# A two-layer attention and expert kernel: three first loads instead of four, and the partner rows by lane exchange

## The chip, the cores and the metric

The kernel runs on the 8 cores of one Trainium2 chip, without any traffic between them: each core takes 4 of the 32 sequences. The metric is the device time of the slowest core in microseconds (us).

## The reference

Each of 32 sequences has 128 rows of 128 numbers, x, and as many context rows. Two layers are computed on them.

```
x = x + attention0(layernorm(x), ctx, ctx)   # 16 heads of 8, rotation, softmax, output product
x = x + experts(layernorm(x))                # 8 experts, the best 2 per row, 128 -> 256 -> 128, relu
x = x + attention1(layernorm(x), ctx, ctx)   # as above with biases and a causal window of 64
x = x + ffn(layernorm(x))                    # ternary weights, rows rounded to 8 bits, gelu, 128 -> 512 -> 128
```

The rotation turns pairs of features of queries and keys by an angle that depends on the row: `r = a*cos + partner(a)*sin'`, where the partner of feature e is e^1 in layer 0 and e^4 in layer 1, and sin' carries the sign. All heads have the same table of 8 features.

## The kernel before

A *unit* is one sequence in one layer: units 0 to 3 are layer 0, units 4 to 7 layer 1. Everything lies in SBUF once it is loaded. Features stand on the 128 partitions for queries and keys, so a partner is another partition. The kernel gets it by projecting twice: with the weights and with the weights' columns swapped (`wk0`, `wq0`, `wk1`, `wq1` hold both, 256 columns). `project_k` and `project_q` (L645 to L677) write both halves to a PSUM bank; `rotate_k` and `rotate_q` (VectorE, L1210 and L1231) multiply both by the table in one operation of 256 columns for each sequence; `rotated_k` and `rotated_q` (L1219, L1236) add the halves. In layer 1 ScalarE first adds the biases, one operation a half (`bias_k` L1018, `bias_q` L1028), and GpSimd rotates the keys (`rotate_k1` L504, `rotated_k1` L513).

The scores of 4 heads at a time are one product of a 32-row strip of Q with keys that are masked for each head: `K4`, 128 x 512, made by ScalarE in 4 operations for units 0 and 1 (`mask_keys_act`, L1010) and by GpSimd in one for the others (`mask_keys`, L485). `scores` (L725) fills two pairs of banks, `maxima` (L1242) takes each head's maximum from them, `max_high` and `max_low` (L1254, L1260) split it in two bf16 numbers, `turn_max` (L738) turns them. `turned_products` (L757) and `turned_shift` (L768) make the transposed scores less their maximum, `exps` (L1051) their exponentials, `weighted` (L787) the weighted values; then come denominators, division, output product and residual. The experts' products are L876 and L891.

The order is written out by hand, one list for each engine (the last lines of each engine's part), and semaphores tie the lists together. PSUM's eight banks are given out in `BANKS`; a bank's next use waits until its last one is read (`held_before`).

Inputs come as *packs*, 128 rows each, in one transfer each. SyncE issues a, c, d, f, g, i and three bias rows (L422 to L425), ScalarE b, q, e, j, h (L979). The first unit needs four: a (x0 and the identity), b (its context and the keys' weights), c (table and masks), q (queries' weights). Until they are there TensorE runs matmuls on ones (`keep_warm`, L612). VectorE clears the values of layer 0 (L1164), GpSimd those of layer 1 (L453). The start of TensorE's list:

```
keep_warm(9, "xn", 0); project_k(0); keep_warm(1, "xn", 0); turn_xn(0); keep_warm(2, "q", 0); project_q(0)
keep_warm(2, "xn", 2); project_k(1); keep_warm(2, "xn", 2); scores(0); turn_xn(1); project_k(2); turn_xn(2)
```

Of the kernel before, what the change touches and what calls it, by code (L numbers as in the profile page):

```python
# [5 lines left out]
F32 = mybir.dt.float32  # L6
# [41 lines left out]
KEYS_ON_ACT = (0, 1)  # L48

# [50 lines left out]
    "j": (("wk1", 2 * D), ("wq1", 2 * D), ("wv1", D), ("rope1", 2 * 128), ("mask", ROWS * 2 * 64), ("bq", 2), ("bk", 2),  # L100
# [5 lines left out]
def build(nc, t, out):  # L106
    ctx = ExitStack()
    with ctx:
# [20 lines left out]
        wq, wk, wv = [split("wq0", 2), split("wq1", 2)], [split("wk0", 2), split("wk1", 2)], [packed("wv0"), packed("wv1")]  # L129
        rope = [split("rope0", 2), split("rope1", 2)]  # L130
# [113 lines left out]
        v_zeroed = sem("v_zeroed")  # L244
        pick_ready = sem("pick_ready")
# [21 lines left out]
        q_biased = sem("q_biased")  # L267
        q_ready = sem("q_ready")
        q4_ready = sem("q4_ready")
        k_ps = sem("k_ps")  # L270
        k_turning = sem("k_turning")
        k1_turning = sem("k1_turning")
        k1_ready = sem("k1_ready")
        k_biased = sem("k_biased")
        k_ready = sem("k_ready")
# [157 lines left out]
        def _(pool):  # L433
# [10 lines left out]
            def constants(i):  # L444
# [10 lines left out]
            def spread_pick():  # L455
                if unseen(pool, loaded["c"], 16):
                    pool.wait_ge(loaded["c"], 16)
# [18 lines left out]
            def mask_keys(u):  # L476

                L, s = sequence(u)
                if unseen(pool, loaded["c"], 16):
                    pool.wait_ge(loaded["c"], 16)  # L480
# [7 lines left out]

            def mask_queries(u):
                if unseen(pool, loaded["c"], 16):  # L490
                    pool.wait_ge(loaded["c"], 16)
# [96 lines left out]
            inverse_std(0, 0); constants(4); norm_eps(0, 1); inverse_std(0, 1); norm_eps(0, 2); inverse_std(0, 2)  # L588
# [14 lines left out]
        def _(pe):  # L603
# [36 lines left out]
            def project_k(j):  # L640
# [6 lines left out]
                if first + n > 2:  # L647
                    if unseen(pe, loaded["e"], 16):
                        pe.wait_ge(loaded["e"], 16)
# [5 lines left out]
                for i in range(2):  # L655
                    at = bank("k", j)[:, i * n * 128:(i + 1) * n * 128]
                    for b in range(n):
                        mm = pe.matmul(at[:, b * 128:(b + 1) * 128], wk[L][:, i, :], ctxT[first + b], start=True,  # L658
# [3 lines left out]
            def project_q(u):  # L662
                L, _ = sequence(u)
                if u == 0:
                    if unseen(pe, loaded["q"], 16):
                        pe.wait_ge(loaded["q"], 16)
# [7 lines left out]
                for i in range(2):  # L674
                    mm = pe.matmul(bank("q", u)[:, i * 128:(i + 1) * 128], wq[L][:, i, :], xnT[u % 2][:, :],  # L675
# [3 lines left out]
            def project_v(L):  # L679
                for p in "bde":  # L680
# [15 lines left out]
            def scores(u):  # L696
# [4 lines left out]
                if u in KEYS_ON_ACT:  # L701
                    if unseen(pe, k4_on_act, KEYS_ON_ACT.index(u) + 1):
                        pe.wait_ge(k4_on_act, KEYS_ON_ACT.index(u) + 1)
                else:
# [8 lines left out]
                if L == 1:  # L713
                    if unseen(pe, loaded["j"], 16):
                        pe.wait_ge(loaded["j"], 16)
                    if unseen(pe, loaded["d"], 16):
                        pe.wait_ge(loaded["d"], 16)
# [862 lines left out]
```

## Time and profile before

| what | us |
|---|---|
| median of 3 runs | 110.79 (110.54 to 111.46) |
| the profiled execution | 110.94 |
| its span, core 2, the longest | 108.8 |
| spans of the eight cores | 107.9 to 108.8 |
| busy in the span: TensorE, VectorE | 98.2, 72.1 |
| busy in the span: ScalarE, GpSimd | 60.1, 51.2 |

The span runs from the first instruction to the last; the profiled execution took 2.1 us more than it. A matrix product of 128 x 128 float32 numbers leaves two records, so the 4 records of `project_q(0)` are its two products. Times in the timeline are from the span's start, and an entry can stand for several instructions of one line. PE is TensorE, DVE VectorE, ACT ScalarE, POOL GpSimd, SP SyncE; SPq and ACTq are the issues of loads on their queues. L12 is line 12 of the kernel before.

### The profile page before, as it was taken

The numbers are of one execution on the slowest core, as the hardware profiler recorded it, in microseconds if no ns is written. First come the engines' busy times: TensorE is split into PE (matmuls) and PEld (weight loads), VectorE is DVE, ScalarE is ACT, GpSimd is POOL, SyncE is SP. The second block draws the span as 40 slices with busy tenths as digits, with TensorE's granted clock in tenths as the row PEclk, the third lists the DMA queues.
The fourth block names the chain that finished last, engine by engine and source line by source line (L and its number), as shares of the span: only waits on it lengthen the run. The fifth ranks groups of instructions, "written<-read, shape, count | busy, mean of one in ns | idle before, by whom it ended". The sixth has DMA issues, their size and how long they took to land.

```text
span 108.8 us, 2897 instructions; the slowest of 8 cores (107.9 to 108.8 us)
## 1 busy us (share of the span) xinstructions
PE 98.2 (90%) x1092; PEld 69.2 (64%) x1092; DVE 72.1 (66%) x245; ACT 60.1 (55%) x149; POOL 51.2 (47%) x101
## 2 busy tenths in 40 slices
PE   6999794989999999999999999999799899888860
PEld 2365662575777999989999959594446457431540
DVE  5328998866751605459563779998957408998850
ACT  5041627282599492263665834280586577799950
POOL 8602867008440373959750749903997007190000
PEclk9999999999999999999999999999999999999999
DMA  3998999400000000000000000000000000000012
GB/s 76 178 280 275 322 320 298 109 3 6 0 0 0 6 6 0 0 0 6 0 0 0 0 6 0 3 0 0 6 0 6 0 6 0 3 0 0 0 30 73
DMA packets 2606, 5.49 MB, mean 50 GB/s; under 512 B 288, under 2 KB 1824, under 8 KB 2336
## 3 DMA queue, kind: packets, MB, share of 16 engines
q1 hardware_dynamic: 1872, 2.88, 9.5%
q10 hardware_dynamic: 720, 2.43, 7.5%
q8 instruction: 9, 0.15, 0.5%
q14 instruction: 5, 0.04, 0.1%
HBM read 5.04 MB, written 0.26 MB: 49 GB/s over the span
## 4 chain that ended last, share of the span: by engine, by line
PE 49%; DVE 21%; issue 9%; POOL 9%; ACT 5%; DMA 4%; DVEq 0%; POOLq 0%; ACTq 0%
PE PS L876 12%; PE PS L891 11%; DVE nmax L1242 6%; PE PS L725 4%; PE PS L787 4%; DMA pack_b<-in_pack_b 4%; PE PS L757 3%; POOL Qmasked L496 3%; PE PS L658 2%; ACT P L1051 2%; PE PS L675 2%; DVE absmax L1428 2%; DVE stats L1177 1%; POOL fw1q L543 1%; PE PS L862 1%
## 5 line engine op out<-in xcount | busy, mean ns | idle before, releaser
L1242 DVE TENSOR_REDUCE nmax<-PS 128x8 f32<-128x1024 f32 x16 | 19.1, 1217 | 3.9 <-PE PS L725 3.8
L1092 ACT ACTIVATE hid<-PS,pack_f 128x128 f32<-128x128 f32 (+1 forms) x48 | 16.5, 404 | 8.6 <-PE PS L876 8.4
L1051 ACT ACTIVATE P<-PS 128x1024 f32<-128x1024 f32 x16 | 15.9, 1029 | 5.4 <-PE PS L768 5.4
L876 PE MATMUL PS<-xgT,pack_g 128*128 128x128 f32 (+1 forms) x96 | 16.8, 312 | 0.0
L891 PE MATMUL PS<-pack_h,hid 128*128 128x128 f32 x128 | 16.7, 276 | 0.0
L464 POOL TENSOR_SCALAR var_eps<-moments 128x1 f32<-128x1 f32 x16 | 3.6, 227 | 27.4 <-DVE moments L1182 27.2
L891 PEld LDWEIGHTS PS<-pack_h,hid 128*128 128x128 f32 x128 | 15.6, 192 | 0.2
L876 PEld LDWEIGHTS PS<-xgT,pack_g 128*128 128x128 f32 x96 | 13.8, 191 | 0.8
L725 PE MATMUL PS<-Kmasked,Q 32*128 32x512 f32 x64 | 9.1, 639 | 1.9 <-DVE nmax L1242 1.5
L473 POOL TENSOR_TENSOR rstd<-var_eps,minus_half 128x1 f32<-128x1 f32 x16 | 9.0, 568 | 0.6
L757 PE MATMUL PS<-Qmasked,K 32*128 32x512 f32 x64 | 9.0, 633 | 0.1
L496 POOL TENSOR_TENSOR Qmasked<-Q,pack_c 128x512 f32<-128x512 f32 x8 | 8.2, 1038 | 1.0 <-DVE Q L1236 1.0
L787 PE MATMUL PS<-P,V 128*32 128x128 f32 x256 | 8.4, 276 | 0.0
L994 ACT COPY xnT<-PS 128x128 f32<-128x128 f32 x8 | 2.1, 265 | 10.7 <-PE PS L623 10.6
L612 PE MATMUL PS<-warm 128*128 128x512 bf16 x16 | 6.5, 540 | 1.0 <-POOL warm L437 1.0
L787 PEld LDWEIGHTS PS<-P,V 128*32 128x32 f32 x256 | 6.4, 109 | 1.1 <-issue 0.3
L1349 DVE SCALAR_TENSOR_TENSOR pack_e<-PS,comb,pack_e 128x128 f32<-128x128 f32 x16 | 5.5, 346 | 2.1 <-PE PS L891 1.8
L485 POOL TENSOR_TENSOR Kmasked<-K,pack_c 128x512 f32<-128x512 f32 x6 | 6.2, 1038 | 0.4 <-DVE K L1219 0.4
L504 POOL TENSOR_TENSOR ktmp<-kbias,pack_j 128x512 f32<-128x512 f32 x2 | 2.5, 1271 | 6.5 <-ACT kbias L1018 6.5
L1349 DVE SCALAR_TENSOR_TENSOR pack_a<-PS,comb,pack_a 128x128 f32<-128x128 f32 x8 | 2.8, 345 | 4.1 <-PE PS L891 4.0
L768 PEld LDWEIGHTS PS<-mT,pick 32*128 32x128 bf16 x128 | 2.8, 93 | 4.3 <-issue 4.3
L1060 ACT COPY oT<-PS 128x256 f32<-128x256 f32 x8 | 3.0, 376 | 3.9 <-PE PS L787 3.9
(175 smaller groups left out, 192.9 us busy)
## 6 DMA issues: line engine op xcount, KB each, us to landing
pack_g<-in_pack_g SPq DMA_DIRECT2D x1, 1024.0 KB, 13.1
pack_h<-in_pack_h ACTq DMA_DIRECT2D x1, 1024.0 KB, 16.5
pack_j<-in_pack_j ACTq DMA_DIRECT2D x1, 706.5 KB, 12.6
pack_i<-in_pack_i SPq DMA_DIRECT2D x1, 512.0 KB, 16.6
pack_e<-in_pack_e ACTq DMA_DIRECT2D x1, 320.0 KB, 7.1
fb<-in_fb SPq DMA_DIRECT2D x1, 256.0 KB, 16.3
out_x<-yout SPq DMA_DIRECT2D x4, 64.0 KB, 2.2
pack_f<-in_pack_f SPq DMA_DIRECT2D x1, 212.0 KB, 7.1
```

Source lines behind the costliest of these rows:

```text
L473: pool.tensor_tensor(rstd[:, ln, s:s + 1], var_eps[:, ln, s:s + 1], minus_half[:, :], ALU.pow).then_inc(rstd_ready[ln], 1)
L496: pool.tensor_tensor(Q4[u % 4][:, :, :], Q[u][:, :].unsqueeze(1).broadcast_to([128, PER_ROW, 128]), hmask.unsqueeze(2).broadcast_to([128, ...
L612: pe.matmul(bank(*use)[:, 0:512], warm[:, :], warm[:, :].unsqueeze(1).broadcast_to([128, 4, 128]), start=True, stop=True)
L725: mm = pe.matmul(into[r], Q[u][row_group(r), :], K4[u][row_group(r), :, :], start=(L == 0), stop=True, skip_group_check=True)
L757: pe.matmul(into[r], K[L][row_group(r), s, :], Q4[u % 4][row_group(r), :, :], start=(L == 0), stop=False, skip_group_check=True)
L787: mm = pe.matmul(bank("o", u)[32 * i:32 * i + 32, 128 * p:128 * p + 128], V[L][:, s, first:first + 32], P[u % 4][:, h, :], start=(a == 0), ...
L876: mm = pe.matmul(bank("hid", g, e)[:, c * n * 128:(c + 1) * n * 128], w1[:, e, c * 128:(c + 1) * 128], xgT[g][:, :, :], start=True, stop=T ...
L891: mm = pe.matmul(bank("y", g, e)[:, b * 128:(b + 1) * 128], hid[expert(g, e) % HID_BUFFERS][:, c, b, :], w2[:, e, c, :], start=(c == 0), s ...
L1051: act.activation(P[u % 4][:, 8 * p:8 * p + 8, :], bank("turned", u, p).rearrange("p (h q) -> p h q", h=8), ACT.Exp).then_inc(exp_ready, 1)
L1092: act.activation(hid[expert(g, e) % HID_BUFFERS][:, c, 0:n, :], bank("hid", g, e)[:, c * n * 128:(c + 1) * n * 128].rearrange("p (b q) -> ...
L1242: dve.tensor_reduce(nmax[:, u, 8 * p:8 * p + 8], bank("max", u, p).rearrange("p (h k) -> p h k", h=8), AX.X, ALU.max, negate=True).then_in ...
L1349: dve.scalar_tensor_tensor(x, bank("y", g, e)[:, b * 128:(b + 1) * 128], comb[:, first + b, e:e + 1], x, ALU.mult, ALU.add).then_inc(m_y_a ...
```

## The change

Layer 0. The packs of the first unit are a (x0, identity, masks), r and b (ctx0, `wk0`, `wq0`, one copy each). Pack r is the rotation table once for each distinct feature and quadrant: 32 rows of 256 numbers, which ScalarE's queue loads to every fourth partition of a tile that VectorE has cleared; a VectorE lane exchange (`stream_shuffle`, within groups of 32 partitions) spreads them to all 128 (`spread_angles`). The first keys and the first queries are projected once; VectorE multiplies the one half by both tables, exchanges the lanes of the second product (`partner_k`, `partner_q`) and subtracts, as the sine has the other sign at the partner. The swapped weights for the other units of layer 0 come with packs d (keys) and v (queries). The old e is split in e (x2, x3, the bf16 identity; SyncE) and v (ctx2, ctx3, `wv0`; ScalarE). SyncE's order is a, d, e, f, g, i; ScalarE's r, b, v, j, h.

Layer 1. All keys, and the queries of units 4 and 5, are projected and biased once; a lane exchange on VectorE makes the partner half (`partner_k1`, `partner_q1`) ahead of the product with the table.

Others. Two of the four masks of unit 0's keys go from ScalarE to GpSimd (`mask_half`). The zeros of layer 1's values are a ScalarE copy for three sequences of four. TensorE has two warming matmuls fewer.

```diff
+HALF_ON_ACT = PER_ROW // 2
+PARTNER = [lane ^ 1 for lane in range(32)]
+FAR_PARTNER = [lane ^ (DH // 2) for lane in range(32)]
+EXCHANGED = (0, 4, 5)
+APART = 32 // DH
+SAME_ANGLE = [APART * (lane % DH) for lane in range(32)]
 PACKS = {
-    "a": (("x0", D), ("ident", 128)),
-    "b": (("ctx0", S), ("wk0", 2 * D)),
-    "c": (("rope0", 2 * 128), ("hmask", PER_ROW), ("pick", PER_ROW)),
-    "q": (("wq0", 2 * D),),
-    "d": (("x1", D), ("ctx1", S), ("identb", 64)),
-    "e": (("x2", D), ("x3", D), ("ctx2", S), ("ctx3", S), ("wv0", D)),
+    "a": (("x0", D), ("ident", 128), ("hmask", PER_ROW), ("pick", PER_ROW)),
+    "r": (("angles", 2 * 128),),
+    "b": (("ctx0", S), ("wk0", D), ("wq0", D)),
+    "d": (("x1", D), ("ctx1", S), ("wk0_partner", D)),
+    "e": (("x2", D), ("x3", D), ("identb", 64)),
+    "v": (("ctx2", S), ("ctx3", S), ("wv0", D), ("wq0_partner", D)),
...
-            for p in "acdfgi":
+            for p in "adefgi":
...
+                if i in (4, 5):
+                    if unseen(pool, v1_zeroed, 1):
+                        pool.wait_ge(v1_zeroed, 1)
...
+            def mask_half(u):
...
+                if unseen(pool, k1_partner, layer1_run(j) + 1):
+                    pool.wait_ge(k1_partner, layer1_run(j) + 1)
...
-            inverse_std(0, 0); constants(4); norm_eps(0, 1); inverse_std(0, 1); norm_eps(0, 2); inverse_std(0, 2)
+            inverse_std(0, 0); constants(4); mask_half(0); norm_eps(0, 1); inverse_std(0, 1); norm_eps(0, 2); inverse_std(0, 2)
...
-                for i in range(2):
+                for i in range(2 if L == 0 and j else 1):
...
-                for i in range(2):
+                for i in range(1 if u in EXCHANGED else 2):
...
-            keep_warm(9, "xn", 0); project_k(0); keep_warm(1, "xn", 0); turn_xn(0); keep_warm(2, "q", 0); project_q(0)
+            keep_warm(8, "xn", 0); project_k(0); keep_warm(1, "xn", 0); turn_xn(0); keep_warm(1, "q", 0); project_q(0)
...
+            def angles_in():
+
+                act.wait_ge(angles_zeroed, 1)
+                act.dma_start(packs["r"][0:128:APART, :], t["pack_r"]).then_inc(loaded["r"], 16)
+
+            def zero_values_of_layer1():
+
+                act.wait_ge(v_zeroed, 1)
+                act.copy(V[1][:, 1:4, :], V[0][:, 0:3, :]).then_inc(v1_zeroed, 1)
...
-                for i in range(PER_ROW):
+                for i in range(PER_ROW if u else HALF_ON_ACT):
...
-            first_table(); second_queue("bqejh"); xnT_out(0); mask_keys_act(0); xnT_out(1); mask_keys_act(1); xnT_out(2)
+            first_table(); angles_in(); second_queue("bvjh"); zero_values_of_layer1(); xnT_out(0); mask_keys_act(0); xnT_out(1); mask_keys_act(1); xnT_out(2)
...
+            def zero_angles():
+                dve.memset(angles, 0.0).then_inc(angles_zeroed, 1)
...
-                dve.memset(V[0][:, :, :], 0.0).then_inc(v_zeroed, 1)
+                dve.memset(V[0][:, 0:3, :], 0.0).then_inc(v_zeroed, 1)
...
+                dve.stream_shuffle(rope0[:, :, :].rearrange("p a t -> p (a t)"), angles, SAME_ANGLE).then_inc(rope_ready, 1)
...
+                dve.stream_shuffle(kbias[0][:, 0, :], ktmp[0][:, 1, :], PARTNER).then_inc(k_partner, 1)
...
+                dve.stream_shuffle(kbias[j][:, 1, :], kbias[j][:, 0, :], FAR_PARTNER).then_inc(k1_partner, 1)
...
+                dve.stream_shuffle(qbias[u % 2][:, 1, :], qbias[u % 2][:, 0, :], FAR_PARTNER).then_inc(q1_partner, 1)
...
+                dve.stream_shuffle(qbias[0][:, 0, :], qtmp[0][:, 1, :], PARTNER).then_inc(q_partner, 1)
...
-            zero_values(); norm_stats(0, 0); norm_moments(0, 0); normalise(0); rotate_k(0); rotated_k(0)
-            rotate_q(0); norm_stats(0, 1); rotated_q(0); norm_moments(0, 1); rotate_k(1); rotated_k(1)
+            zero_angles(); zero_values(); norm_stats(0, 0); norm_moments(0, 0); spread_angles(); normalise(0); rotate_k(0); partner_k(); rotated_k(0)
+            rotate_q(0); partner_q(); norm_stats(0, 1); rotated_q(0); norm_moments(0, 1); rotate_k(1); rotated_k(1)
...
-            rotated_q(3); divide(0); weight_sums(0); maxima(3, 0); maxima(3, 1); max_high(3); denominators(1)
-            divide(1); weight_sums(1); max_low(3); residual(0); weight_scale_out(); residual(1); norm_stats(1, 0)
+            rotated_q(3); divide(0); weight_sums(0); partner_k1(3); maxima(3, 0); maxima(3, 1); max_high(3); denominators(1)
+            divide(1); weight_sums(1); max_low(3); partner_k1(4); residual(0); weight_scale_out(); residual(1); norm_stats(1, 0)
...
-            moe_add(1, 2); moe_top(2); moe_add(1, 3); rotate_q(4); moe_add(1, 4); gate_first(2); moe_add(1, 5)
-            rotated_q(4); moe_add(1, 6); moe_add(1, 7); rotate_q(5); norm_stats(2, 2); norm_moments(2, 2)
+            moe_add(1, 2); moe_top(2); moe_add(1, 3); partner_q1(4); rotate_q(4); moe_add(1, 4); gate_first(2); moe_add(1, 5)
+            rotated_q(4); moe_add(1, 6); moe_add(1, 7); partner_q1(5); rotate_q(5); norm_stats(2, 2); norm_moments(2, 2)
```

## Rows read from the trace of the kernel before

**Rows 1.** The chain in order of time, core 2: start us, us, what

```profile
26.84 1.09 PE PS L658 x8
...
59.07 0.55 PE PS L675 x4
...
60.58 0.68 PE PS L675 x4
```

**Rows 2.** Stretch, length, busy us (xcount) of PE, PEld, DVE, ACT, POOL; core 2

```profile
10.00:18.20 8.20, 6.01 (x67) 4.11 (x59) 8.08 (x19) 3.85 (x10) 5.91 (x10) 1.00 0.96 309
30.00:57.00 27.00, 27.00 (x266) 24.29 (x265) 13.84 (x68) 16.28 (x44) 15.48 (x33) 1.00 0.01 2
```

**Rows 3.** Spans and granted TensorE clock of two cores

```profile
core 2: 108.8 us, clock 1.000
...
core 6: 108.1 us, clock 0.993
```

**Rows 4.** Timeline of core 6: start us, us, engine, line, operation, tiles

```profile
8.56 1.14 PE L725 MATMUL PS<-Kmasked,Q 32*128 32x512 f32 x8
```

**Rows 5.** Loads of core 2: issues, KB each, us from issue to landing

```profile
pack_b<-in_pack_b ACTq DMA_DIRECT2D x1, 192.0 KB, 4.0
pack_d<-in_pack_d SPq DMA_DIRECT2D x1, 160.0 KB, 5.6
pack_c<-in_pack_c SPq DMA_DIRECT2D x1, 132.0 KB, 4.4
pack_a<-in_pack_a SPq DMA_DIRECT2D x1, 128.0 KB, 2.1
pack_q<-in_pack_q ACTq DMA_DIRECT2D x1, 128.0 KB, 5.5
```

**Rows 6.** Timeline of core 2, 0 to 11 us; [idle before <-releaser]

```profile
0.98 4.02 PE L612 MATMUL PS<-warm 128*128 128x512 bf16 x9 [0.98 <-POOL warm L437]
...
1.11 0.40 ACTq L979 DMA_DIRECT2D pack_b<-in_pack_b  x1
...
1.16 0.43 SPq L422 DMA_DIRECT2D pack_c<-in_pack_c  x1
1.24 1.82 DVE L1164 MEMSET V<- 128x2112 f32 x1 [1.24 <-PEq L1573]
...
1.54 0.45 ACTq L979 DMA_DIRECT2D pack_q<-in_pack_q  x1
...
1.64 0.42 SPq L422 DMA_DIRECT2D pack_d<-in_pack_d  x1
...
5.12 1.22 PE L658 MATMUL PS<-pack_b 128*128 128x128 f32 x4
...
7.43 0.68 PE L675 MATMUL PS<-xnT,pack_q 128*128 128x128 f32 x4
...
8.15 0.42 DVE L1231 TENSOR_TENSOR qtmp<-PS,pack_c 128x256 f32<-128x256 f32 x1 [1.02 <-PE PS L675]
...
8.70 0.28 DVE L1236 TENSOR_TENSOR Q<-qtmp 128x128 f32<-128x128 f32 x1
...
9.35 1.14 PE L725 MATMUL PS<-Kmasked,Q 32*128 32x512 f32 x8
...
10.73 1.19 DVE L1242 TENSOR_REDUCE nmax<-PS 128x8 f32<-128x1024 f32 x1
```

**Rows 7.** Timeline of core 2, 25 to 30 us

```profile
25.54 2.36 DVE L1242 TENSOR_REDUCE nmax<-PS 128x8 f32<-128x1024 f32 x2 [1.10 <-PE PS L725]
...
29.28 0.17 DVE L1260 TENSOR_TENSOR msplit<-nmax,msplit 128x16 bf16<-128x16 f32 x1
...
29.54 0.22 PE L738 MATMUL PS<-pack_d,msplit 128*128 128x128 bf16 x1
```

**Rows 8.** Timeline of core 2, GpSimd near 68 us

```profile
68.15 0.58 POOL L473 TENSOR_TENSOR rstd<-var_eps,minus_half 128x1 f32<-128x1 f32 x1
```

**Rows 9.** Timeline of core 5, its first keys

```profile
5.35 0.71 PE L658 MATMUL PS<-pack_b 128*128 128x128 f32 x4 [0.78 <-DMA pack_b<-in_pack_b]
```

More of the change, by code:

```diff
@@ L128, in build @@
         ctxT = [packed(f"ctx{s}") for s in range(B)]
-        wq, wk, wv = [split("wq0", 2), split("wq1", 2)], [split("wk0", 2), split("wk1", 2)], [packed("wv0"), packed("wv1")]
-        rope = [split("rope0", 2), split("rope1", 2)]
+        wv = [packed("wv0"), packed("wv1")]
+        wq = [[packed("wq0"), packed("wq0_partner")], [split("wq1", 2)[:, i, :] for i in range(2)]]
+        wk = [[packed("wk0"), packed("wk0_partner")], [packed("wk1")]]
+        angles = packed("angles")
+        rope0 = sb("rope0", [128, 2, 128])
+        rope = [rope0[:, :, :], split("rope1", 2)]
         ident, iota, hmask, picksmall, wg = (packed(name) for name in ("ident", "iota", "hmask", "pick", "wg"))
@@ L267, in build @@
         q_biased = sem("q_biased")
+        q1_partner = sem("q1_partner")
         q_ready = sem("q_ready")
@@ L270, in build @@
         k_ps = sem("k_ps")
+        angles_zeroed = sem("angles_zeroed")
+        rope_ready = sem("rope_ready")
+        k_partner = sem("k_partner")
+        q_partner = sem("q_partner")
+        k4_half = sem("k4_half")
         k_turning = sem("k_turning")
@@ L654, in project_k @@
                         pe.wait_ge(used, times)
-                for i in range(2):
+                for i in range(2 if L == 0 and j else 1):
                     at = bank("k", j)[:, i * n * 128:(i + 1) * n * 128]
                     for b in range(n):
-                        mm = pe.matmul(at[:, b * 128:(b + 1) * 128], wk[L][:, i, :], ctxT[first + b], start=True,
+                        mm = pe.matmul(at[:, b * 128:(b + 1) * 128], wk[L][i], ctxT[first + b], start=True,
                                        stop=True, skip_group_check=True)
@@ L679, in project_v @@
             def project_v(L):
-                for p in "bde":
+                for p in "bdv":
                     if unseen(pe, loaded[p], 16):
@@ L1016, in bias_k @@
                     act.wait_ge(k_ps, j + 1)
-                for i in range(2):
-                    mm = act.activation(kbias[j][:, i, :], bank("k", j)[:, i * n * 128:(i + 1) * n * 128], ACT.Identity,
-                                        bias=bk[:, i:i + 1])
-                mm.then_inc(k_biased, 1)
+                act.activation(kbias[j][:, 0, :], bank("k", j)[:, 0:n * 128], ACT.Identity, bias=bk[:, 0:1]
+                               ).then_inc(k_biased, 1)
             def bias_q(u):
@@ L1026, in bias_q @@
                     act.wait_ge(q_turning, u - 1)
-                for i in range(2):
+                for i in range(1 if u in EXCHANGED else 2):
                     mm = act.activation(qbias[u % 2][:, i, :], bank("q", u)[:, i * 128:(i + 1) * 128], ACT.Identity,
@@ L1563, in pack @@
         rows = {**words, **{f"x{s}": [x[s]] for s in range(B)}, **{f"ctx{s}": [c[s]] for s in range(B)}}
+        if p == "r":
+            return rows["angles"][0]
         return np.concatenate([part.reshape(128, -1) for name, _ in PACKS[p] for part in rows[name]], 1)
```

111 lines of the change are left out of this document (83 added, 28 removed).

## The prediction

> **What bounds the kernel now.** The kernel is read in the order: chain, busy time by stretch, loads, and then the timeline of each place that the change touches. The chain that ended last runs through pieces that the change cuts: the second projection of layer 1's keys (L658, 1.09 us) and its first two queries (L675, 0.55 and 0.68) [rows 1]. But a piece's length in the chain is not what cutting it is worth, so the stages were read one by one. From 10.0 to 18.2 us VectorE is busy for 8.08 of 8.20 us; from 30 to 57 us TensorE is busy for 27.00 of 27.00 [rows 2]. So the body is a relay: VectorE holds it early, TensorE in the middle, then VectorE and GpSimd, and a start that comes sooner is passed on. Two cores show that: their spans are 108.1 and 108.8 us [rows 3], and core 6 began its first scores (L725) at 8.56 [rows 4], core 2 at 9.35 [rows 6], nearly the same distance apart. The change acts at three places: the start up to the first scores, layer 1's keys near 24 to 29 us, and layer 1's first two queries near 59 us.
>
> **The start: the loads.** Before, pack_b landed at 1.11+4.0 = 5.11 us, pack_c at 1.16+4.4 = 5.56, pack_q at 1.54+5.5 = 7.04 and pack_d at 1.64+5.6 = 7.24 [rows 5, 6]. A pack is 128 rows. Three packs (384 rows) were in by 5.56 and five (640) by 7.24, so 256 rows in 1.68 us, 152 a microsecond, whatever their length. After the change ScalarE's queue begins with pack_r, which waits for a memset of 256 columns on VectorE. The memset of 2112 columns took 1.82 us from 1.24 [rows 6], so 256 take some 0.25 and r goes out at about 1.55; issues follow each other by some 0.43 (b 1.11, q 1.54), so b goes out at about 1.97, 0.86 late. SyncE's queue has a and then d meanwhile. Rows that are in when b is: a 128, r 32, b 128 and of d between half and all, 352 to 416. Counted from the 384 at 5.56 that is 5.35 to 5.77. I take 5.5, against 5.12, when TensorE started on pack_b [rows 6]. Bounds: 5.1 (b lands 3.1 after its issue, as it can where it shares less; a, nearly alone, took 2.1 [rows 5]) and 5.97 (the same 4.0 from issue).
>
> The Trainium skill (DMA: Bandwidth & Descriptors, Anatomy of one DMA) says that each transfer has about 2 us of fixed cost, mostly for its completion. The 2.1 us of pack_a agrees. By that rule alone a later issue passes wholly into the landing, so 5.97, and the sum below would be 0.47 us worse; by the counting of rows only the part behind the busy engines matters. The sum goes by the rows.
>
> **The start: from pack_b to the first scores.** Before, TensorE went from 5.12 (keys) to 7.43 (queries), 2.31 us, and pack_q had landed only at 7.04; now it comes with b. The four records of the keys took 1.22 us at 1.2 GHz (nine warming matmuls before them took 4.02) and become two, -0.5. The turn of x and ScalarE's copy stay. So queries start at about 5.5+1.8 = 7.3, and some 0.1 sooner since more of the way falls after the rise to 2.4 GHz: 7.2, a gain of 0.2. The projection's 0.68 loses two of four records, -0.25. Then VectorE: product 0.42 (unchanged, a broadcast in place of two halves), the new exchange of lanes, statistics, difference in place of the sum (0.28). No lane exchange is in this trace. Its bounds are 0.17 (two inputs of 16 columns, L1260) and 0.42 (two inputs of 256 columns out of PSUM); I take 0.28, the 128-column sum in SBUF [rows 6, 7]. It also has to wait for the product, which the statistics did not: +0.1. So after the queries -0.25+0.28+0.1 = +0.1, and the whole start gains 0.1 us. With the bounds of the landing (0.4 sooner, 0.47 later) and of the exchange (0.1 either way) it is -0.6 to +0.5.
>
> Beside the path, at nothing: the exchange that spreads the table (256 columns, 0.42 at most) stands before the normalising of x0, which was ready by 4.9 and is wanted at some 6.3; r is ahead of b in one queue, so it can't be later than b. The exchange for the keys (0.28) runs before queries are projected. The first masks are split: two of ScalarE's four go to GpSimd, as one operation; both halves follow the keys and are over before the rotated queries are there, and GpSimd's next work waits for the second statistics. The zeros of layer 1's values move from GpSimd to a copy of 1584 columns on ScalarE; at the memset's 0.86 ns a column that is about 1.4 us (an estimate from another engine's row), between its last issue (near 4.0, five issues of 0.43 behind 1.55) and its first copy near 6.8. If that cover goes, because v_zeroed or the issues come 1.3 us late, the copy of x goes late by the rest. GpSimd's memset of ones, behind it, ends near 5.7, and half the key mask wants it no sooner than 7.3. The one warming matmul less before the queries hides behind ScalarE's copy. Pack_e is now third on SyncE's queue and v third on ScalarE's; both are asked for after 10 us, when more rows than theirs are in by the same counting (a, r, b, d, e and v are 672, near 7.5).
>
> **Layer 1's keys.** Each projection loses half its records. The first stands in a wait for exponentials: nothing. The second loses half of its 1.09 us in the chain, 0.53 [rows 1]. But what comes behind? VectorE runs maxima, split, denominators and a weight sum without a gap from 25.54 until the low half of the split at 29.28+0.17 = 29.45, and TensorE's turn of it (L738) starts at 29.54 [rows 7]. A faster TensorE only waits there. I take 0.05; the bounds are 0 and 0.53. The wide exchange (256 columns, 0.42 at most) waits for one bias of ScalarE instead of two, so GpSimd's product starts at about the time of before. On VectorE the first one fits in the 1.10 us of idle time before the maxima at 25.54 [rows 7]. The second stands between the split and the first residual, which waits for a product that TensorE starts only behind its turn at 29.54, so it has some 0.5 us. Behind them are the maxima and the residual; an exchange of 0.7 us would make them 0.2 late.
>
> **Layer 1's first two queries.** TensorE is the bound here, and the chain holds 0.55 and 0.68 us of L675 [rows 1]; half goes, 0.27+0.33 = 0.6. ScalarE loses two biases and VectorE gains two exchanges (0.28). The first exchange has slack: its sum waits for an expert's product anyway. The second stands ahead of the third statistics, from which GpSimd starts a run that ends with an inverse root at 68.15+0.58 = 68.73 [rows 8]; the normalising that needs it followed at once, with VectorE just free. TensorE's side comes 0.6 sooner and GpSimd's 0.6-0.28, so VectorE waits for it, and VectorE carries the relay by then. I take 0.3; the bounds are 0 and 0.6.
>
> **The sum.** 0.1+0.05+0.3 = 0.45 us less. The profiled execution took 110.94 us (span 108.8 and 2.1 around it), so it would take 110.5; the median shown is 110.79, 0.15 lower, so I say 110.3.
>
> **Rivals.**
> 1. *The start gains all it can.* For it: three packs and a quarter have to be in before the queries are projected, in place of four. If b lands by 5.1 and the clock is up by then, queries start 0.8 sooner and the start gains 0.7; with 0.6 of keys and queries, 110.79-1.3 = 109.5. Against it: b's issue is 0.86 late.
> 2. *The late issue is paid in full.* B lands at 5.97: the start loses 0.37 in place of gaining 0.1, and with 0.35 gained later nothing is left: 110.8. The case where the change doesn't do what it says, with the spread table later than the keys, ends here too.
> 3. *TensorE stays at 1.2 GHz* (the other side). Eight warming matmuls end near 0.98+8*0.45 = 4.55, and with b at 5.5 TensorE idles 0.95 us where it idled 0.12. In this trace the clock had not risen by then: the four key records at 5.12 still took 1.22 us [rows 6], while core 5's took 0.71 at 2.4 GHz [rows 9]. If the gap keeps it down until the first scores, projection (+0.3), the warming and the second keys (+1.3 on TensorE's queue) and the first half of the scores (+0.57) come late; against 0.8 us of slack (first maxima at 10.73 [rows 6], the half done near 9.9) that leaves about 1.5 us: 110.3+1.5 = 111.8. It decides if the clock is still low when the queries are projected. Against it: core 5 idled 0.78 us before those keys, and the clock stayed up. The Trainium skill (TensorE: Matmul & The Clock Gate, Part 1) has the clock follow how busy the engine was lately, which allows this rival.
>
> **How the numbers follow.** Forecast 0.5, rival 1 0.2, rival 2 0.18, rival 3 0.12. A measurement of this kernel can tell about 1%, 1.1 us: under 109.7 or over 111.9. Faster: rival 1 mostly (0.16) and the best of the forecast (0.05), 0.21. Slower: the most part of rival 3 (0.08) and mishaps to the exchange, 0.1. Same: 0.69. The range goes from rival 1 to just short of rival 3's end: 109.2 to 111.6. The forecast's own is 109.7 to 110.9.
>
> **What would show it.** Right: TensorE's first keys near 5.5 us, queries near 7.2, first scores near 9.2, an exchange of 128 columns at 0.2 to 0.35 us; TensorE idle some 0.4 us before the turn of the fourth maxima near 29.5; VectorE waiting for GpSimd before the third normalising of layer 1. Wrong: keys before 5.1 or after 6; warming matmuls that still take 0.43 after 7 us; a chain that loses the full 0.53 at the keys; an exchange of 0.5 us or more.

## The result, and the profile after

The changed kernel is slower: 114.31 us in the median of 5 runs against 110.79 of the kernel before in its own 5, ratio 1.0313 (95% interval 1.0242 to 1.0384). The forecast was 110.3 and its range ended at 111.6. In some executions one die is slowed whatever the kernel: the ratios here leave those out, the medians don't, and where too few others were left no ratio is given. The profiled execution took 114.39 us. Its spans are 110.6 to 112.6 us on the eight cores; those before were 107.9 to 108.8. So the loss is on every core, and core 6 is read here, the longest. In the views below L693 is the projection of keys, L713 of queries, L647 the warming matmuls, L766 the scores, L1245 the normalising of rows, L1329 the exchange for the first queries.

The loads of core 6 (KB, us from issue to landing), to be read with the issues in the timeline below it; they answer to [rows 5]:

```profile
pack_d<-in_pack_d SPq DMA_DIRECT2D x1, 192.0 KB, 3.2
pack_b<-in_pack_b ACTq DMA_DIRECT2D x1, 192.0 KB, 6.7
pack_e<-in_pack_e SPq DMA_DIRECT2D x1, 160.0 KB, 3.6
pack_a<-in_pack_a SPq DMA_DIRECT2D x1, 132.0 KB, 2.2
...
pack_r<-in_pack_r ACTq DMA_DIRECT2D x1, 32.0 KB, 3.8
```

The timeline of core 6 from 0 to 16.7 us, which answers to [rows 6]:

```profile
0.85 0.27 DVE L1213 MEMSET pack_r<- 128x256 f32 x1 [0.85 <-PEq L1680]
...
0.98 3.60 PE L647 MATMUL PS<-warm 128*128 128x512 bf16 x8 [0.98 <-POOL warm L457]
...
1.15 0.55 ACTq L1025 DMA_DIRECT2D pack_r<-in_pack_r  x1
1.16 0.43 SPq L442 DMA_DIRECT2D pack_d<-in_pack_d  x1
...
1.64 0.42 SPq L442 DMA_DIRECT2D pack_e<-in_pack_e  x1
...
1.74 0.59 ACTq L1020 DMA_DIRECT2D pack_b<-in_pack_b  x1
...
4.03 1.51 ACT L1030 COPY V<-V 128x1584 f32<-128x1584 f32 x1 [1.80 <-issue]
...
5.00 0.44 DVE L1222 STREAM_SHUFFLE rope<-pack_r 128x256 f32<-128x256 f32 x1
...
8.50 0.80 PE L693 MATMUL PS<-pack_b 128*128 128x128 f32 x2 [3.92 <-DMA pack_b<-in_pack_b]
...
10.29 0.80 PE L713 MATMUL PS<-xnT,pack_b 128*128 128x128 f32 x2
...
11.60 0.30 DVE L1329 STREAM_SHUFFLE qbias<-qtmp 128x128 f32<-128x128 f32 x1
...
13.06 1.14 PE L766 MATMUL PS<-Kmasked,Q 32*128 32x512 f32 x8
...
15.58 1.20 DVE L1245 TENSOR_SCALAR xn<-pack_e,moments,rstd 128x128 f32<-128x128 f32 x1
15.65 1.04 POOL L529 TENSOR_TENSOR Qmasked<-Q,pack_a 128x512 f32<-128x512 f32 x1
```

What is to be seen: b was issued at 1.74 and landed at 1.74 + 6.7 = 8.4 us, where it had landed at 5.11 [rows 5, 6]. It is last of the first five: a 2.9, d 4.4, r 4.9, e 5.2, b 8.4. TensorE stood idle for 3.92 us (its warming matmuls ended at 4.58) and then began the keys at 8.50, 3.38 us later than at 5.12 [rows 6]. From there to the first scores it took 4.56 us against 4.23, although it had fewer matmuls to do (15 records against 20). The first scores are at 13.06; they were at 9.35 [rows 6]: 3.71 us later. The chain of waits says the same with its own rows:

```profile
1.74 6.72 DMA pack_b<-in_pack_b
...
11.09 0.85 PE PS L647 x2
11.95 0.76 PE PS L693 x4
...
63.50 0.32 PE PS L713 x2
...
64.74 0.25 PE PS L713 x2
```

A load is now a piece of the chain, and two warming matmuls behind the queries take 0.85 us, 0.43 each, which is TensorE at 1.2 GHz (before, nine took 4.02, [rows 6]). On this core the view by stretch gives a granted clock of 1.00 for every stretch of the start, so only the durations tell it.

All eight cores agree on b. The landings (issue plus time to landing) and the first scores, by core:

```
core             0     1     2     3     4     5     6     7
b before       4.8   4.2   5.1   4.9   3.7   5.3   4.0   4.8
b after        6.9   6.7   8.6   6.6   7.9   7.0   8.4   7.4
scores before 8.98  9.04  9.35  8.98  8.85  9.35  8.56  9.27
scores after 12.02 11.89 13.08 11.03 13.08 11.34 13.06 12.59
```

The rest of the body is a fixed relay, as forecast. Its gaps from one unit's first scores to the next one's, core 2 before against core 6 after, are 5.23 and 5.88 (units 0 to 1), 3.68 and 3.67, 6.12 and 6.12, 39.86 and 39.24 (units 3 to 4), 4.48 and 4.48, 5.53 and 5.81 (5 to 6), 6.77 and 6.78. So the account is +3.71 at the first scores, +0.65 in the first gap, -0.62 and +0.28 in layer 1, together +4.0; the spans differ by 112.6 - 108.8 = 3.8, as the work behind the last of these gaps takes 0.2 less.

### The profile page after: what moved, and what is told of

The parts are those of the page before. It is cut to its first block, busy times and chain, and to the rows that moved or that the text cites. A ratio compares the mean times of both kernels' runs of the same rounds, so it can differ in the third digit from the quotient of the medians.

```text
span 112.6 us, 2875 instructions; the slowest of 8 cores (110.6 to 112.6 us)
## 1 busy us (share of the span) xinstructions
PE 97.0 (86%) x1074; PEld 67.8 (60%) x1074; DVE 75.1 (67%) x260; ACT 59.9 (53%) x144; POOL 50.8 (45%) x102
## 4 chain that ended last, share of the span: by engine, by line
PE 48%; DVE 19%; issue 10%; POOL 8%; ACT 6%; DMA 6%; DVEq 0%; POOLq 0%; ACTq 0%
PE PS L917 12%; PE PS L932 11%; DVE nmax L1346 6%; DMA pack_b<-in_pack_b 6%; PE PS L766 5%; PE PS L798 3%; PE PS L828 3%; POOL Qmasked L529 3%; PE PS L647 2%; ACT P L1100 2%; DVE absmax L1532 2%; PE PS L693 1%; POOL fw1q L578 1%; PE PS L903 1%; POOL fw2q L578 1%
## 5 line engine op out<-in xcount | busy, mean ns | idle before, releaser
L917 PE MATMUL PS<-xgT,pack_g 128*128 128x128 f32 (+1 forms) x96 | 16.7, 313 | 0.0
L932 PE MATMUL PS<-pack_h,hid 128*128 128x128 f32 x128 | 16.7, 276 | 0.0
L766 PE MATMUL PS<-Kmasked,Q 32*128 32x512 f32 x64 | 9.1, 639 | 2.4 <-DVE nmax L1346 1.5
L529 POOL TENSOR_TENSOR Qmasked<-Q,pack_a 128x512 f32<-128x512 f32 x8 | 8.2, 1037 | 2.0 <-DVE Q L1340 2.0
L1045 ACT COPY xnT<-PS 128x128 f32<-128x128 f32 x8 | 2.1, 262 | 12.1 <-PE PS L658 12.1
L647 PE MATMUL PS<-warm 128*128 128x512 bf16 x14 | 6.5, 596 | 1.0 <-POOL warm L457 1.0
L507 POOL TENSOR_TENSOR Kmasked<-K,pack_a 128x512 f32<-128x512 f32 x6 | 6.2, 1040 | 0.4 <-DVE K L1293 0.4
## 6 DMA issues: line engine op xcount, KB each, us to landing
pack_j<-in_pack_j ACTq DMA_DIRECT2D x1, 642.0 KB, 12.6
```

The lines of the kernel that those rows point to most:

```text
L529: pool.tensor_tensor(Q4[u % 4][:, :, :], Q[u][:, :].unsqueeze(1).broadcast_to([128, PER_ROW, 128]), hmask.unsqueeze(2).broadcast_to([128, ...
L647: pe.matmul(bank(*use)[:, 0:512], warm[:, :], warm[:, :].unsqueeze(1).broadcast_to([128, 4, 128]), start=True, stop=True)
L766: mm = pe.matmul(into[r], Q[u][row_group(r), :], K4[u][row_group(r), :, :], start=(L == 0), stop=True, skip_group_check=True)
L917: mm = pe.matmul(bank("hid", g, e)[:, c * n * 128:(c + 1) * n * 128], w1[:, e, c * 128:(c + 1) * 128], xgT[g][:, :, :], start=True, stop=T ...
L932: mm = pe.matmul(bank("y", g, e)[:, b * 128:(b + 1) * 128], hid[expert(g, e) % HID_BUFFERS][:, c, b, :], w2[:, e, c, :], start=(c == 0), s ...
```

## The experiments

Kernels of one group shared their runs of the kernel before; ratios are to those.

**Which load is late, and why.** Four orders of the same loads.

```diff
# e1_b_first, in the changed kernel
-            first_table(); angles_in(); second_queue("bvjh"); ...
+            first_table(); second_queue("b"); angles_in(); second_queue("vjh"); ...
```

> The changed kernel with ScalarE's queue b, r, v, j, h (b ahead of r). Theory 1, packs are served about in the order in which their issues end, whatever their queue: only a is ahead of b again, b lands at 4.8 to 5.3 us as before the change (6.7 to 8.6 with it), r near 5.5 to 6, first scores at 9 to 9.5, time near 110.5. Theory 2, r itself is slow because of its 32 rows with a stride: b lands early here too, but r and whatever stands behind it on ScalarE's queue (v) still takes about 3.8 us and delays v past 9. Theory 3, only TensorE's clock matters and the loads don't: time stays near 114.

Measured: 113.21 us, ratio 1.0183 (1.0086 to 1.028). B lands at 3.9 to 5.5 us on the eight cores; now r lands at 6.3 to 7.5, with e, and the rotation waits for it. First scores at 11.3 to 12.2, in place of the 9 to 9.5 expected. So b's lateness came from its place in the issue, and the place only passed to r, which is a quarter of a pack and yet took as long.

```diff
# e2_r_on_sp, in the changed kernel: r on SyncE's queue behind a, ScalarE b, v, j, h
-            for p in "adefgi":
+            sp.dma_start(packs["a"][:, :], t["pack_a"]).then_inc(loaded["a"], 16)
+            sp.wait_ge(angles_zeroed, 1)
+            sp.dma_start(packs["r"][0:128:APART, :], t["pack_r"]).then_inc(loaded["r"], 16)
+            for p in "defgi":
```

> The changed kernel with r issued by SyncE between a and d (SyncE a, r, d, e, f, g, i; ScalarE b, v, j, h). Theory 1 (order of issue): b and r both have only a and each other ahead, b lands by 5.0, r by 5.0, d by 6.2; first scores at 8.3 to 8.9, time 109.5 to 110.3, better than both kernels. Theory 2 (r is slow and holds up its queue): now d and e come late, d past 7.5, b early; scores(1) and the second unit wait, time near 111.5. Theory 3 (clock alone): 114.

Measured: 114.63 us, 1.0325 (1.0145 to 1.0505). B at 3.5 to 4.4 and r at 4.2 to 6.2, so r by itself is not slow. But v now goes out ahead of d and lands at 6.4 to 7.5, d at 8.4 to 10.0, j at 9.9 to 10.8 and e at 12.9 to 14.2. First scores at 10.5 to 12.1 wait for d, second ones at 17.4 to 18.9 for e. The loads land in the order in which their issues end, over both queues together: a, b, r, v, d, j, e, h. That the time lies near the 114 of the clock theory is chance, as these waits name loads.

```diff
# e3_e_waits, in the changed kernel
+            for p in "ad":
+                sp.dma_start(packs[p][:, :], t[f"pack_{p}"]).then_inc(loaded[p], 16)
+            sp.wait_ge(loaded["b"], 16)
+            for p in "efgi":
```

> The changed kernel, but SyncE issues e, f, g, i only once b has landed; r stays ahead of b on ScalarE's queue. Theory 1: a, r and d (288 rows) are ahead of b and nothing shares with it, so b lands at 5.0 to 5.8 us although its issue is as late as with the change; first scores 9.2 to 10, time near 111. Theory 2 (r holds up its queue): b lands at 6.7 or later as with the change, because r is still ahead of it, time near 114.

Measured: 117.21 us. B at 6.1 to 7.6, only 0.7 us sooner than after the change on the mean of the cores and later than the 5.0 to 5.8 expected, and what it still shared with was not taken apart; e went behind j and h, and landed at 13.7 to 15.2. First scores at 9.06 to 12.4, second at 18 to 21. So to hold one queue back only lets the other in: e was part of what stood before b, not all.

```diff
# e7_b_late, in the kernel BEFORE: ScalarE's first issue waits for a memset of 960 columns
-            first_table(); second_queue("bqejh"); ...
+            first_table(); act.wait_ge(b_held, 1); second_queue("bqejh"); ...
-            zero_values(); ...
+            hold_b(); zero_values(); ...
```

> The kernel before the change with one addition: ScalarE's first issue waits for a memset of 960 columns, so b is issued at about 1.75 us as with the change, ahead of q; nothing else is changed and there is no r. Theory 1: c and d are issued before b, so b lands at 5.8 to 6.8 us, q near 8, first scores 10 to 11, time 1.01 to 1.025 of the kernel before. If a later issue only shifts the landing by its own 0.63 us: b at 5.5, time 1.005. If r is the cause and not the order: as the latter.

Measured: 116.68 us, 1.0519 (1.0423 to 1.0614). This kernel has no r and none of the exchanges; the edit makes b's issue 0.78 us later, 1.89 in place of 1.11, and with it the issues behind b on ScalarE's queue. Timeline of its core 6:

```profile
1.16 0.43 SPq L424 DMA_DIRECT2D pack_c<-in_pack_c  x1
...
1.64 0.42 SPq L424 DMA_DIRECT2D pack_d<-in_pack_d  x1
1.89 0.38 ACTq L981 DMA_DIRECT2D pack_b<-in_pack_b  x1
...
8.53 1.22 PE L660 MATMUL PS<-pack_b 128*128 128x128 f32 x4 [3.52 <-DMA pack_b<-in_pack_b]
...
11.04 1.02 PE L677 MATMUL PS<-xnT,pack_q 128*128 128x128 f32 x4
```

B is issued behind c and d and lands behind them: a, c, d, b on all eight cores, b at 6.9 to 8.5 us. A delay of 0.78 us at the issue is one of 3.1 at the landing on the mean of the cores (3.7 to 5.3 before); e8_layer1, of the same group and with the old start, has b at 4.2 to 5.8. So the cause of b's late landing is shown without anything of the change's own work in it. Its size was missed: 5.8 to 6.8 us was expected. The time holds more than b's part. Pack q lands at 8.5 to 11.0 (6.0 to 7.3 before), first scores are at 12.2 to 14.7, and the keys and queries above took 1.22 and 1.02 us, where core 6 before had 0.61 and 0.68. (The values' memset also starts 1.0 us later here, 2.24; TensorE's wait names pack_b, not it.)

**The clock.**

```diff
# e4_16_warm, in the changed kernel
-            keep_warm(8, "xn", 0); project_k(0); ...
+            keep_warm(16, "xn", 0); project_k(0); ...
```

> The changed kernel with 16 warming matmuls instead of 8 ahead of the first keys, loads as they are. The loads' part stays (b at 6.7 to 8.6 us). If TensorE's clock was low at the first unit because it had idled from 4.6 us, its rise comes before the first keys, records of keys and queries take half, and the first scores come 4.0 us or less after b's landing instead of 4.6 to 5.1: time 0.8 to 1.2 us under the changed kernel's 114.3. If the clock has nothing to do with it: unchanged.

Measured: 112.6 us, 1.0107 (1.0024 to 1.0189), though b still lands at 7.2 to 9.0. Timeline of core 2:

```profile
0.98 4.99 PE L647 MATMUL PS<-warm 128*128 128x512 bf16 x16 [0.98 <-POOL warm L457]
8.03 0.49 PE L693 MATMUL PS<-pack_b 128*128 128x128 f32 x2 [2.06 <-DMA pack_b<-in_pack_b]
...
9.20 0.49 PE L713 MATMUL PS<-xnT,pack_b 128*128 128x128 f32 x2
...
10.93 1.14 PE L766 MATMUL PS<-Kmasked,Q 32*128 32x512 f32 x8
```

The same queries take 0.49 us in place of 0.80, and from the keys to the first scores it is 2.90 us on seven cores, in place of 4.3 to 5.1 (4.56 on core 6). Core 5's queries take 0.80 here too; it needs 4.31 us and has the longest span, 112.0. So against the same kernel with the clock up, TensorE at 1.2 GHz costs 1.4 to 2.2 us, 1.66 on core 6. That is not a part of the 3.71 us on top of b's 3.38: the kernel before began its keys at 1.2 GHz too, and of the 3.71 only 0.33 lie between keys and scores, as 15 records at the slow clock take about as long as the 20 before did. In the change TensorE got there in two ways. On cores 0, 1, 2, 6 and 7 the eight warming matmuls ended at 4.57 or 4.58, 0.45 us each, and the keys behind the gap took 0.79 or 0.80: the clock had not risen. On cores 3, 4 and 5 it had risen, and fell at the gap or shortly behind it. By stretch on core 5 of the changed kernel, the granted clock being the third number from the end (start:end, length, busy of PE, PEld, DVE, ACT, POOL, clock, DMA share, GB/s):

```profile
4.50:6.70 2.20, 0.00 (x0) 0.00 (x0) 0.67 (x3) 1.22 (x1) 0.21 (x1) 1.00 0.97 243
6.70:8.00 1.30, 0.96 (x5) 0.61 (x5) 0.42 (x1) 0.00 (x0) 0.00 (x0) 0.83 0.98 319
8.00:9.00 1.00, 1.00 (x5) 0.57 (x4) 0.59 (x3) 0.52 (x2) 0.21 (x1) 0.50 0.90 294
```

TensorE has nothing to do from 4.5 to 6.7 and beyond, begins the keys at full clock, and from 8.0 is granted 0.50 of it, 1.2 GHz, while it is busy all the time. The Trainium skill (TensorE: Matmul & The Clock Gate, Part 1) has the clock follow how busy the engine was lately; these rows agree.

**The order put right.**

```diff
# e5_order, in the changed kernel: SyncE a, r (as in e2), d, e, v, f, g, i; ScalarE b, the zeros, j, h
-            for p in "adefgi":
+            for p in "devfgi":
-            first_table(); angles_in(); second_queue("bvjh"); zero_values_of_layer1(); ...
+            first_table(); second_queue("b"); zero_values_of_layer1(); second_queue("jh"); ...
```

> The changed kernel with another division of the loads: SyncE a, r, d, e, v, f, g, i; ScalarE b, then the copy of zeros, then j and h. Theory 1 as it stands after three load orders: transfers are served in the order of their issues, with the next one or two sharing, and take time by their size; r at the head of a queue costs b only its place. Then b lands at 3.5 to 4.5 us, r at 4.2 to 6, d at 5.5 to 6.5, e by 7.5, first scores at 8 to 9, time at 0.98 to 0.995 of the kernel before. Theory 2 (r, with its 32 strided rows, slows what stands behind it on its own queue): d lands past 8 us, as when r stood ahead of d before, and the time is 1.02 or more of the kernel before.

Measured: 114.57 us, 1.0316 (1.0257 to 1.0374). The start is mended: b at 3.5 to 4.7, r 3.8 to 5.5, d 5.9 to 7.0, first scores at 7.7 to 8.7 (core 0 10.16). The second scores came at 14.3 to 19.5. Timeline and loads of core 7:

```profile
2.81 0.43 SPq L445 DMA_DIRECT2D pack_v<-in_pack_v  x1
2.81 1.51 ACT L1033 COPY V<-V 128x1584 f32<-128x1584 f32 x1 [0.59 <-DVE V L1219]
2.82 0.35 ACTq L1023 DMA_DIRECT2D pack_j<-in_pack_j  x1
...
13.75 1.23 PE L696 MATMUL PS<-pack_v,pack_b 128*128 128x128 f32 x4 [3.22 <-DMA pack_v<-in_pack_v]
```

```profile
pack_j<-in_pack_j ACTq DMA_DIRECT2D x1, 642.0 KB, 7.8
pack_v<-in_pack_v SPq DMA_DIRECT2D x1, 256.0 KB, 10.9
```

J's issue began 0.01 us later than v's and ended at 3.17, v's at 3.24; j, with 642 KB, landed first (10.6) and v at 13.7. The ends of the issues set the order. The time is the one that theory 2 gave, but d landed at 5.9 to 7.0 and not past 8, so r is not its cause: v is. The keys that waited for it (13.75) took 1.23 us, at 1.2 GHz again. It also puts a limit on the prediction's rule of rows: j has 128 of them like d, which by that rule is 0.84 us, and in e9 below it lands 1.7 to 2.7 us behind the load ahead of it. The zeros, queued between b and j, kept j back from 1.5 us, when b's issue ended, to 2.82, just behind the end of VectorE's memset of 1584 columns at 2.78 (the copy waited 0.59 us for it). It was 0.07 us too short to let v go first.

```diff
# e9_one_queue, in the changed kernel: ScalarE issues b alone, SyncE a, r (as in e2) and all others
-            for p in "adefgi":
+            for p in "devfjgih":
-            first_table(); angles_in(); second_queue("bvjh"); ...
+            first_table(); second_queue("b"); ...
-            ...; moe_add(1, 7); partner_q1(5); rotate_q(5); norm_stats(2, 2); norm_moments(2, 2)
+            ...; moe_add(1, 7); norm_stats(2, 2); norm_moments(2, 2); partner_q1(5); rotate_q(5)
```

> The changed kernel with ScalarE issuing b alone and SyncE all the rest in the order of need: a, r, d, e, v, f, j, g, i, h; and unit 5's exchange behind the third statistics. Theory 1, now with sizes (landing in the order in which issues end, the next one or two sharing): b 3.5 to 4.5 us, r 4 to 5.5, d 6 to 7, e 7 to 8, and v, which with j issued ahead of it landed at 11 to 14, at 8.5 to 10. First scores at 8 to 8.7, second scores at 13.5 to 14.2, time at 0.985 to 0.995 of the kernel before. If one queue alone can't keep the DMA engines busy: v past 11, second scores past 15, time above the kernel before.

Measured: 111.01 us, 0.9891 (0.9811 to 0.9972). It is far ahead of the changed kernel (1.0313) and, by less than 2%, of the kernel before; the six runs of the kernel before that the ratio counts have a median of 111.18, so the gain may be smaller than the ratio says. E10_layer1_q5 of the same group, which keeps the old start, did as well (110.89). B is in at 3.7 to 4.1, r 3.9 to 5.4, d 5.8 to 7.2, e 7.1 to 7.9, v 8.1 to 9.1, j 10.8 to 12.6. It differs from e6_order_q5 below only in that j and h stand behind v, which landed at 11.0 to 13.6 there. First scores are at 7.53 to 8.31, on core 6 at 10.16, spans 106.5 to 107.2 and on core 6 109.2. Timeline of core 2:

```profile
1.11 0.37 ACTq L1023 DMA_DIRECT2D pack_b<-in_pack_b  x1
1.17 0.52 SPq L443 DMA_DIRECT2D pack_r<-in_pack_r  x1
...
4.37 0.64 PE L696 MATMUL PS<-pack_b 128*128 128x128 f32 x2
...
6.00 0.49 PE L716 MATMUL PS<-xnT,pack_b 128*128 128x128 f32 x2
...
7.92 1.14 PE L769 MATMUL PS<-Kmasked,Q 32*128 32x512 f32 x8
```

The queries (0.49) are at 2.4 GHz now on seven cores without any more warming, since b is there when it ends. On core 6 r landed last, at 5.4, and the spread of the table stands ahead of the normalising on VectorE; TensorE waited, its queries took 0.80, and the scores came 2 us later than elsewhere. One core is enough to set the time: the 2.0 us by which its span exceeds the next are what this order still loses to chance.

**Layer 1.**

```diff
# e8_layer1, in the kernel BEFORE: only the exchanges of layer 1
-                for i in range(2):      # project_k, bias_k; project_q and bias_q for u in (4, 5)
+                for i in range(1 if L else 2):
...
+            ...; partner_k1(3); maxima(3, 0); ...; partner_k1(4); residual(0); ...
+            ...; partner_q1(4); rotate_q(4); ...; partner_q1(5); rotate_q(5); norm_stats(2, 2); norm_moments(2, 2)
```

> The kernel before the change with the layer 1 part alone: keys and the queries of units 4 and 5 projected and biased once, lanes exchanged on VectorE. The prediction's terms for it are 0.05 and 0.3 us; the intervals between scores in the changed kernel say 0.62 less from unit 3 to 4 and 0.29 more from unit 5 to 6. Expected: those two intervals, spans 0.33 us less, ratio 0.997. If the keys' 0.53 us were worth something, 0.992; if the exchanges cost more than they save, 1.0 or above.

Measured: 111.44 us, 0.9971 (0.9908 to 1.0035). The gaps of units 3 to 4 and 5 to 6 are 39.24 and 5.82 against 39.86 and 5.53: -0.62 + 0.29 = -0.33, as in the full change. The time alone can't tell that from nothing; the gaps, which differ by 0.02 at most between cores, can.

```diff
# e6_order_q5: e5 and this; e10_layer1_q5: e8 and this
-            ...; moe_add(1, 7); partner_q1(5); rotate_q(5); norm_stats(2, 2); norm_moments(2, 2)
+            ...; moe_add(1, 7); norm_stats(2, 2); norm_moments(2, 2); partner_q1(5); rotate_q(5)
```

> As e5_order, and the last exchange and product of queries (unit 5) stand behind the third statistics on VectorE. From the sixth to the seventh scores it takes 5.82 us with the change and 5.53 before; if that 0.29 us is the wait of VectorE for GpSimd that the prediction named, it is 5.5 here, and the time 0.3 us under e5_order. If it has another cause, it stays 5.8.

> The kernel before the change with the layer 1 part alone, and unit 5's exchange behind the third statistics: intervals 39.24 (unit 3 to 4), 4.62 (4 to 5) and 5.53 (5 to 6), so 0.15 us under e8_layer1 and 0.48 under the kernel before: ratio 0.9955. If the start varies more than that, the spans less the time of the first scores show it.

Measured: e6 114.26 us, no ratio; e10 110.89, 0.9886 (0.9817 to 0.9955). The gap of units 5 to 6 is back at 5.53 in e6 and at 5.63 in e10, from 5.82, on every core; that of 4 to 5 goes from 4.48 to 4.63. So the statistics' place behind the second exchange was what gave 0.29 back, and moving them nets 0.14 us in e6 and 0.04 in e10. E10's gap was expected at 5.53; why it stays 0.10 above that is open. The ratio of e10 is better than the gaps can make it (0.33 + 0.04 us is 0.3%). The rest may lie in how often a core of either kernel starts late, as six of e10's cores did in its trace (first scores at 9.5 to 12.1), but that trace is of a run that the ratio leaves out, so this is not shown.

## Why the prediction was wrong

**The step that failed is the landing of b.** "SyncE's queue has a and then d meanwhile", and so 352 to 416 rows ahead of b, counted rows of b's own queue and the first two of the other. By the prediction's own numbers SyncE's third issue, e, was due at 1.64 (where d stood, [rows 6]) and b only at 1.97. The runs put one order over both queues, by the end of the issue: in the change a, d, r, e, b. All eleven packs land in the order in which their issues end, on every core of all twelve traces; in the change r's issue even began first (1.15 against 1.16) but ended behind d's (1.70 against 1.59), and d landed first. Rows in when b is: 128 + 128 + 32 + 128 + 128 = 544, and up to 672 with f beside it. By the same counting, 384 at 5.56 and 152 a microsecond, that is 6.6 to 7.5 us; measured were 6.6 to 8.6, on three cores more than 7.5. So the list was wrong, and the counting of rows falls short too: in e3, where e is out of the way and the prediction's own 416 rows are ahead, b landed at 6.1 to 7.6 and not by 5.77. The place in the order tells as much as the rows. As the fifth load b landed at 6.6 to 8.6, where the fifth before, d, did at 6.9 to 7.8; as the fourth (e3) at 6.1 to 7.6, where the fourth before, q, did at 6.0 to 7.3. Whether r, with 32 rows, costs as much as a full pack, and what the loads issued behind b take from it, no run decides. e7_b_late shows the late landing without r.

The memset took 0.27 us (0.25 forecast) and began at 0.85, so r went out at 1.15 and not at 1.55; r's issue took 0.55, not 0.43; b went out at 1.74 against 1.97. Both small terms were kinder than forecast and the landing was still 1.1 to 3.1 us later than 5.5. A cost per microsecond of issue delay was the wrong picture: what counts is how many loads go by. Rival 2, "the late issue is paid in full", had b land 4.0 us after its issue [rows 5], at 5.97; it was 6.7 us after. So the bound of 0.47 us for a later landing fell short, and the range, which ended just below rival 3 alone, had no room for a late b and a slow clock together. The Trainium skill (DMA: Bandwidth & Descriptors, Queues, rings and completion order) has the DMA engines go round-robin between queues, a packet at a time. With that alone b, ahead of v on its own queue and with e on the other, would share from its issue on; in the traces e lands 0.5 to 3.2 us before b, 3.2 on core 6, so here the order of issue is the better guide.

**Rival 3 came true on top.** It was given 0.12, with 1.5 us, and its condition was that the clock be low when the queries are projected. It was: 0.80 us for two records, and warming matmuls of 0.43 after 7 us, named in the list of wrong signs. Against a clock that is up from the keys on, its price measured 1.66 us (e4); against the forecast's 3.7 us from b to the first scores, part of which was at 1.2 GHz already, 4.56 is 0.86 more. The failed step made it worse, with a gap of 3.92 us in place of 0.95. But 0.12 looks low even for the landing that was forecast. In e8_layer1, with the old start and nine warming matmuls, core 0 had b at 5.8 and a gap of 0.89, and it stayed at 1.2 GHz into the queries (four records each: 1.22, and 1.06 where core 2 of the kernel before had 0.68 [rows 6]):

```profile
5.89 1.22 PE L664 MATMUL PS<-pack_b 128*128 128x128 f32 x4 [0.89 <-DMA pack_b<-in_pack_b]
...
8.40 1.06 PE L681 MATMUL PS<-xnT,pack_q 128*128 128x128 f32 x4
```

Its first scores came at 11.02, 5.13 us after the keys. The case against the rival, core 5's clock that stayed up over 0.78 us [rows 9], holds for a core where the clock had risen before the gap; after the change the same core 5 idled 2.61 us and lost the clock.

**The first gap, 0.65 us of core 6, was in no step.** There the third unit's normalising takes 1.20 us beside GpSimd's product; see the last section. On core 2, which began its first scores at nearly the same time (13.08), it was not held (0.33 us), and the gap was 5.01 in place of 5.88:

```profile
15.60 0.33 DVE L1245 TENSOR_SCALAR xn<-pack_e,moments,rstd 128x128 f32<-128x128 f32 x1
15.78 1.05 POOL L529 TENSOR_TENSOR Qmasked<-Q,pack_a 128x512 f32<-128x512 f32 x1
```

So the hold is worth some 0.87 there. It is not the only thing that moves this gap: seven cores of e4, with no hold, have 5.65 or 5.66, against 5.22 to 5.24 on seven cores before and 5.81 on core 6 before. That part stays open.

**From b to the first scores** the prediction had 9.2 - 5.5 = 3.7 us. Measured from the keys were 4.3 to 5.1 with the queries at the low clock and 2.90 in e4 at the high one, so the forecast, which had the clock rise on the way, lies between. The exchange of 128 columns took 0.30 (0.28 taken), that of 256 columns 0.44 (0.42 at most), each with a further 0.01 for its mask. The copy of zeros took 1.51 us (1.4 estimated), 4.03 to 5.54, long over before ScalarE's first copy at 9.98. R was not the late one.

**Layer 1's keys: right in kind.** 0.05 was taken, against 0.53 in the chain. Core 6's turn of the fourth maxima came 5.25 us after the fourth unit's first scores, where it had been 29.54 - 24.38 = 5.16 on core 2 [rows 7 for the 29.54]. Before, on core 2:

```profile
24.38 1.14 PE L725 MATMUL PS<-Kmasked,Q 32*128 32x512 f32 x8 [0.47 <-ACT P L1051]
```

So the cut is worth nothing and the turn comes 0.09 later, just below the bound of 0. The rows that show it, of after:

```profile
28.73 1.14 PE L766 MATMUL PS<-Kmasked,Q 32*128 32x512 f32 x8 [0.91 <-ACT P L1100]
...
32.40 1.14 PE L798 MATMUL PS<-Qmasked,K 32*128 32x512 f32 x8 [0.27 <-DVE nmax L1346]
...
33.98 0.23 PE L779 MATMUL PS<-pack_e,msplit 128*128 128x128 bf16 x1
```

TensorE now waits 0.27 us for VectorE's maxima just behind the shorter projection, one product sooner than forecast: the maxima, not the turn, take up the slack first.

**Layer 1's queries: right.** Their pieces in the chain went from 0.55 and 0.68 [rows 1] to 0.32 and 0.25, 0.66 us less (0.6 forecast). Given back were 0.29 (0.28 forecast), in the place named: VectorE waits for the inverse root.

```profile
72.22 0.57 POOL L495 TENSOR_TENSOR rstd<-var_eps,minus_half 128x1 f32<-128x1 f32 x1
...
72.90 0.67 DVE L1245 TENSOR_SCALAR xn<-pack_e,moments,rstd 128x128 f32<-128x128 f32 x1 [0.27 <-POOL rstd L495]
```

The entry at 72.90 is idle for 0.27 before it, released by GpSimd's `rstd`. Before, behind the root of [rows 8], VectorE was just free and has no such wait:

```profile
68.84 0.67 DVE L1187 TENSOR_SCALAR xn<-pack_e,moments,rstd 128x128 f32<-128x128 f32 x1
```

Layer 1 gives 0.33 net against 0.35 in the sum (e8). The gain was real and small, and 3.71 us had gone before the first scores.

## What to carry to other kernels

List every load of all queues by the end of its issue and read off the place of the one that the first work waits for; a load that slips 0.6 to 0.8 us at its issue pays for each one that passes it (2.9 and 3.1 us here, on the mean of the cores). Put the load that everything needs first on its queue with no wait ahead of it, and don't let a long load be issued beside a short one that is wanted sooner. If a start depends on a load, warm TensorE until it lands. A gap that begins before the clock has risen costs the slow clock as well, and having risen is not enough: core 5 of e4, after 16 warming matmuls, lost it over a gap of 2.13 us, where core 2 kept it over 2.06.

## What the runs showed of the hardware that was not expected

VectorE's normalising (one input of 128 columns in SBUF) is held by a GpSimd product of 512 columns that runs beside it. Core 3 of the kernel after:

```profile
13.54 1.19 DVE L1245 TENSOR_SCALAR xn<-pack_e,moments,rstd 128x128 f32<-128x128 f32 x1
13.61 1.04 POOL L529 TENSOR_TENSOR Qmasked<-Q,pack_a 128x512 f32<-128x512 f32 x1
```

On six of the eight cores it is held so, for 0.46 to 1.20 us in all, and whenever it starts it ends 0.07 to 0.09 us behind GpSimd: 14.73 against 14.65 on core 3, 14.94 against 14.85 on core 5, 16.78 against 16.69 on core 6. Alone it takes 0.33 to 0.35 us. As the end is fixed and the length is not, it is a wait, not a slower rate. On core 2 it started 0.18 us ahead of GpSimd and was not held. The Trainium skill (SBUF — State Buffer, SBUF: two separate sides) calls the ports that the two share "an exclusive lock, not a bandwidth split"; the traces agree on that. It gives the lock to whichever operation starts first; on cores 3 and 6 the record of the held one begins 0.07 us before GpSimd's, so the start of a record doesn't tell who has it.
